# Attention and a Winograd-style FFN on 8 cores: one transposing transfer per query tile, one mask and one maximum for two heads, a wider stage order

**Profile.** How to read it: one execution, slowest core, us unless ns; L and a number is a source line. 1 busy time by engine, 2 the same in 40 slices (tenths; PEclk the granted TensorE clock), 3 DMA queues, 4 the chain that set the end, 5 groups by cost and what they waited for, 6 DMA issues and landing times.

```text
span 2481.2 us, 50486 instructions; the slowest of 8 cores (2454.9 to 2481.2 us)
## 1 busy us (share of the span) xinstructions
PE 2284.4 (92%) x16924; PEld 1353.2 (55%) x16924; DVE 1673.6 (67%) x3354; ACT 894.2 (36%) x2028; POOL 551.2 (22%) x677
## 2 busy tenths in 40 slices
PE   7789999997989878889889899999998999999998
PEld 6457667755647546566465574444443444444443
DVE  6568778877778567887778878422225767767775
ACT  4334434444444334344444433110113334334333
POOL 0113223322222122222222223322221111111111
PEclk9999999998989989999999999999999999999999
DMA  8247776676866347776656667577544565564462
GB/s 258 62 81 148 137 134 112 139 131 124 156 127 128 86 106 149 139 119 149 127 129 142 133 145 176 168 247 259 188 143 104 155 142 115 147 161 112 135 157 81
DMA packets 675008, 350.64 MB, mean 141 GB/s; under 512 B 577728, under 2 KB 627136, under 8 KB 673472
## 3 DMA queue, kind: packets, MB, share of 16 engines
q1 hardware_dynamic: 674752, 347.41, 61.0%
HBM read 137.56 MB, written 70.25 MB: 84 GB/s over the span
## 4 chain that ended last, share of the span: by engine, by line
PE 53%; DVE 15%; SPq 10%; issue 9%; DMA 9%; ACT 3%; POOL 2%; DVEq 1%; ACTq 0%; POOLq 0%
PE pb L877 23%; PE pb L787 8%; PE pb L804 7%; PE pb L772 7%; DMA x<-r_sb 4%; SPq L544 4%; DVE stats L1046 3%; DVE pb L1045 3%; SPq L540 2%; DVE wreg L1063 2%; PE pb L827 2%; PE pb L855 2%; PE pb L756 2%; POOL wreg L1524 2%; DMA r_sb<-phb 1%
## 5 line engine op out<-in xcount | busy, mean ns | idle before, releaser
L772 PE MATMUL pb<-xt,wreg 128*128 128x256 bf16 x5760 | 687.3, 277 | 67.3 <-DVE k_sb L983 54.2
L772 PEld LDWEIGHTS pb<-xt,wreg 128*128 128x128 bf16 x5760 | 551.8, 99 | 182.2 <-issue 103.6
L1524 POOL TENSOR_SCALAR wreg<-wreg,stats 128x384 bf16<-128x384 f32 (+2 forms) x512 | 370.6, 737 | 1065.0 <-DVE stats L1052 1060.4
L1340 ACT ACTIVATE wreg<-pb,stats 128x384 f32<-128x384 f32 (+2 forms) x512 | 286.9, 561 | 684.4 <-DVE stats L1046 681.4
L787 PE MATMUL pb<-wreg,xt 128*128 128x512 bf16 x1536 | 361.5, 390 | 36.6 <-DVE k_sb L983 27.9
L1063 DVE SCALAR_TENSOR_TENSOR wreg<-wreg,stats 128x384 bf16<-128x384 f32 (+2 forms) x512 | 321.9, 673 | 9.3 <-POOL wreg L1524 7.9
L1046 DVE TENSOR_REDUCE stats<-pb 128x1 f32<-128x384 f32 (+2 forms) x512 | 272.8, 533 | 54.5 <-DVE pb L1045 2.3
L787 PEld LDWEIGHTS pb<-wreg,xt 128*128 128x128 bf16 x1536 | 146.0, 100 | 221.4 <-issue 64.9
L1045 DVE TENSOR_TENSOR pb<-pb,wreg 128x256 f32<-128x256 f32 (+1 forms) x512 | 208.0, 406 | 43.6 <-PE pb L827 43.5
L1495 POOL TENSOR_TENSOR stats<-stats,cst_s 128x1 f32<-128x1 f32 (+1 forms) x97 | 58.7, 605 | 711.2 <-DVE stats L948 694.5
L877 PE MATMUL pb<-wreg,xt 128*128 128x512 bf16 (+1 forms) x972 | 213.8, 376 | 0.0
(11 more groups left out here) (104 smaller groups left out, 2475.7 us busy)
## 6 DMA issues: line engine op xcount, KB each, us to landing
x_sb<-x SPq DMA_DIRECT2D x64, 512.0 KB, 5.6
r_sb<-x SPq DMA_DIRECT2D x32, 512.0 KB, 4.4
x<-r_sb SPq DMA_DIRECT2D x32, 512.0 KB, 3.7
wreg<-x SPq DMA_DIRECT2D x32, 512.0 KB, 6.7
y<-wreg SPq DMA_DIRECT2D x64, 256.0 KB, 3.2
wreg<-wreg SPq DMA_TRANSPOSE x576, 2.9
trig<-o_sb SPq DMA_DIRECT2D x64, 128.0 KB, 2.0
sums<-o_sb SPq DMA_DIRECT2D x32, 256.0 KB, 3.2
```

Source lines behind the costliest of these rows:

```text
L772: t = e.matmul(bank[b][:, 0:256], a, r, start=(kc == 0 and i == 0), stop=(kc == 7 and i == 2))
L1340: e.activation(p32[:, u + c0:u + 384], bank[banks[e2]][:, c0:384], AF.Exp, bias=stats[:, col + e2:col + e2 + 1], scale=1.0, accum_out=stat ...
L1524: e.tensor_scalar(ph[:, h + c0:h + 384], p32[:, u + c0:u + 384], stats[:, col + 4 + e2:col + 5 + e2], 1.0, op0=ALU.mult, op1=ALU.mult).the ...
```

**Timings so far.**

| what | before |
|---|---|
| time, median of 3 | 2497.09 us |
| time of the profiled execution | 2482.74 us |
| its span, slowest core (8 cores: 2454.9 to 2481.2) | 2481.2 us |
| PE busy (all matmuls) | 2284.4 us, 92% |
| DVE busy | 1673.6 us, 67% |
| ACT busy | 894.2 us, 36% |
| POOL busy | 551.2 us, 22% |
| granted TensorE clock, mean of the slowest core | 0.970 |
| transposing transfers of the softmax | x576, 2.9 us to landing |

**Computes.**

```python
# x: [16, 2048, 1024] f32; 16 heads of 64, window 256
def layer(x, wq, wk, wv, wo, theta, phi, theta_noise, phi_noise):
    h = layernorm(x)
    q, k, v = (split_heads(h @ w.T) for w in (wq, wk, wv))      # blocks of 256 rows
    # each block of 256 queries sees its own 256 keys and the 256 before them
    s = q @ concat(k_before, k_own).T / 8
    s = where((ki >= qi + 1) & (ki <= qi + 256) & (key exists), s, -huge)
    x = x + layernorm((softmax(s) @ concat(v_before, v_own)) @ wo.T)
    h = layernorm(x)
    real, imag = h @ cos(theta + theta_noise), h @ sin(phi + phi_noise)
    return x + layernorm(sqrt(real**2 + imag**2))
```

**Modification.** Four parts.

1. The masks of the two heads are added by one VectorE instruction over two neighbouring PSUM banks, and both maxima are taken by one instruction. The score banks are allocated in pairs for that, and the mask is stored twice.
2. The high and low parts of a query tile lie side by side, and one transposing transfer takes all of them (12 tiles of 128, or 8 or 4 in the first block of a sequence) after both parts of both heads are ready. It was two transfers (four in the first block), the first of them after the high parts alone.
3. The list of side work gets more places between a load and its use, starts the first chunk together with the load of x, normalises x before the second chunk, and `attend_out` stands before the second `soft`.
4. The weight and sums loads of the FFN are spread over more output blocks, and `rows_parts(0)` begins two blocks sooner, with a place of its own for the high part.

```diff
     def trig_chunk(i):
-        return [("t_load", i), [], [], ("t_sum", i), ("t_sin", i), [("t_high", i, 0), ("t_quart", i, 0)],
-                [("t_low", i, 0), ("t_quart", i, 1)], [("t_store", i), ("t_quart", i, 2)], [],
-                ("t_high", i, 1), ("t_low", i, 1), ("s_store", i)]
+        return [("t_load", i), [], [], [], ("t_sum", i), [], ("t_sin", i), [], [("t_high", i, 0), ("t_quart", i, 0)],
+                ("t_quart", i, 1), [("t_low", i, 0), ("t_quart", i, 2)], ("t_store", i), [],
+                ("t_high", i, 1), [], ("t_low", i, 1), ("s_store", i)]
     def wo_chunk(k):
-        return [("wo_load", k), [], [], ("wo_high", k), ("wo_low", k), ("wo_store", k)]
+        return [("wo_load", k), [], [], [], [], ("wo_high", k), [], ("wo_low", k), ("wo_store", k)]
...
         if g + 2 < NB:
-            later += [("x_load", g + 2)] + [[]] * 3
-            for c in chunks[g * 24 // (NB - 2):(g + 1) * 24 // (NB - 2)]:
+            mine = chunks[g * 24 // (NB - 2):(g + 1) * 24 // (NB - 2)]
+            later += [[("x_load", g + 2), mine[0][0]]] + mine[0][1:]
+            later += x_norm(g + 2) + [[], ("xt_rows", g + 2)]
+            for c in mine[1:]:
                 later += c
-            later += x_norm(g + 2) + [[], ("xt_rows", g + 2)]
...
             nxt("soft", 0)
             go()
+            emit("attend_out", g, s)
             nxt("soft", 1)
             go()
-            emit("attend_out", g, s)
             go()
...
+    loads = {15: ("trig_load", 0, 0), 3: ("trig_load", 0, 1), 4: ("trig_load", 1, 0), 5: ("trig_load", 1, 1),
+             6: ("sums_load", 0, 0), 7: ("sums_load", 0, 1), 8: ("sums_load", 1, 0), 10: ("sums_load", 1, 1)}
...
-        rows = rows_parts(0) if b == LAST_O else []
+        if b == LAST_O - 2:
+            rows = rows_parts(0)
         for n, f in enumerate(o_steps(b)):
...
-            if n > 2:
+            if n % 3 == 2 or (n % 3 == 1 and b == LAST_O):
                 run(rows, 1)
...
             def soft(g, hp, qs):                      # sync_program
...
-                sp.wait_ge(po_prob.at(g, hp, qs, 1))
                 if g * HP + hp > 1:
                     sp.wait_ge(pe_av.at(*before(g, hp, 2)))
-                for block in range(2):
-                    if block:
-                        sp.wait_ge(ve_plo.at(g, hp, qs, 1))
-                    src, t0 = qs * 1536 + block * 768, qs * 12 + block * 6
-                    if c0 == 0:
-                        e.dma_start_transpose(out=to[:, t0:t0 + 6, :], in_=halves_of[:, src:src + 768]).then_inc(
-                            *landed(g, hp, qs).land(g, hp))
...
+                sp.wait_ge(po_prob.at(g, hp, qs, 1), ve_plo.at(g, hp, qs, 1))
+                e.dma_start_transpose(out=to[:, qs * 12:qs * 12 + n, :],
+                                      in_=halves_of[:, qs * 1536:qs * 1536 + n * 128]).then_inc(
+                    *landed(g, hp, qs).land(g, hp))
...
             def scores(g, hp, qs, banks):             # vector_program
...
-                for e2 in range(2):
-                    sc = bank[banks[e2]][:, c0:384]
-                    if c0 == 0:
-                        edge = bank[banks[e2]][:, 0:512].rearrange("p (a b) -> p a b", b=256)[:, :, 0:128]
-                        medge = mask.rearrange("p (a b) -> p a b", b=128)
...
-                    own(e.tensor_tensor(edge, edge, medge, ALU.add))
-                    e.tensor_reduce(stats[:, col + e2:col + e2 + 1], sc, axis=AX.X, op=ALU.max,
-                                    negate=True).then_inc(*ve_top.tick(g, hp, qs, e2))
+                pair = score_banks[(banks[0] - SB[0]) // 2][:].rearrange("p (e c) -> p e c", e=2)
+                sc = pair[:, :, c0:384]
+                if c0 == 0:
+                    edges = pair.rearrange("p e (a b) -> p e a b", b=256)[:, :, :, 0:128]
+                    own(e.tensor_tensor(edges, edges, mask2.rearrange("p e (a b) -> p e a b", b=128), ALU.add))
...
+                e.tensor_reduce(stats[:, col:col + 2], sc, axis=AX.X, op=ALU.max, negate=True).then_inc(
+                    *ve_top.tick(g, hp, qs))
...
             def scores(g, hp, qs, banks):             # scalar_program, the exponential
-                    ac.wait_ge(ve_top.at(g, hp, qs, e2))
+                    ac.wait_ge(ve_top.at(g, hp, qs))
```

More of the change, by code:

```diff
@@ L267, in work_order @@
     turn["banks"] = tuple(range(8))
+    loads = {15: ("trig_load", 0, 0), 3: ("trig_load", 0, 1), 4: ("trig_load", 1, 0), 5: ("trig_load", 1, 1),
+             6: ("sums_load", 0, 0), 7: ("sums_load", 0, 1), 8: ("sums_load", 1, 0), 10: ("sums_load", 1, 1)}
+    rows = []
     for b in O_LIST[2:]:
@@ L270, in work_order @@
             emit("a_load", 4)
-            emit("trig_load", 0)
         if 3 < b < LAST_O:
             emit("a_load", b + 1)
[L274 to L280, removed]
+        if b in loads:
+            emit(*loads[b])
+        if b == 9:
             emit("x_load", NB)
-        rows = rows_parts(0) if b == LAST_O else []
+        if b == LAST_O - 2:
+            rows = rows_parts(0)
         for n, f in enumerate(o_steps(b)):
@@ L340, in build @@
         stats = E(nc.sbuf_tensor("stats", [128, 180], F32))
-        bank = [E(nc.psum_tensor(f"pb{i}", [128, 512], F32)) for i in range(8)]
+        low_banks = [E(nc.psum_tensor(f"pb{i}", [128, 512], F32)) for i in range(2)]
+        score_banks = [E(nc.psum_tensor(f"ps{i}", [128, 1024], F32)) for i in range(2)]
+        high_banks = [E(nc.psum_tensor(f"pb{i}", [128, 512], F32)) for i in range(6, 8)]
+        bank = low_banks + [t[:, h * 512:(h + 1) * 512] for t in score_banks for h in range(2)] + high_banks
         def signal(name):
@@ L392, in build, with split, pt_tile @@
         pt = [pad[:, 9216 + i * 3072:12288 + i * 3072].rearrange("p (t c) -> p t c", c=128) for i in range(2)]
-        mask = pad[:, 15360:15616]
+        mask = pad[:, 15360:15872]
+        mask2 = mask.rearrange("p (e c) -> p e c", e=2)
         def unit(e2, qs):
             return (qs * 2 + e2) * 384
[L399 to L405, removed]
+        def split(g, e2, qs):
+            w = len(tiles(g, qs)) * 128
+            return qs * 1536 + e2 * w, qs * 1536 + (2 + e2) * w
+        def pt_tile(g, low, e2, qs, p):
+            n = len(tiles(g, qs))
+            return qs * 12 + (low * 2 + e2) * n + p - (3 - n)
         def before(g, hp, n):
@@ L423, in ao_place @@
         def ao_place(b):
-            return {0: 0, 1: 1}.get(b, 2 + b % 2)
+            return {0: 0, 1: 1, LAST_O - 1: 4}.get(b, 2 + b % 2)
         def ao_in(b):
-            if b == NB - 1:
+            if b == NB - 1 or ao_place(b) == 4:
                 return aoh[:], aol[:]
@@ L470, in s_rows, with s_high @@
             return xt_sb[1][:].bitcast(F32) if b == 0 else r_sb[:]
+        def s_high(b):
+            return xt_sb[0][:, 2048:4096] if b == 0 else obf
         def tail(b):
@@ L529, in soft @@
             def soft(g, hp, qs):
-                c0 = tiles(g, qs)[0] * 128
+                n = len(tiles(g, qs)) * 4
                 to, halves_of = pt[side(g, hp)], phl[side(g, hp)]
-                sp.wait_ge(po_prob.at(g, hp, qs, 1))
                 if g * HP + hp > 1:
                     sp.wait_ge(pe_av.at(*before(g, hp, 2)))
-                for block in range(2):
-                    if block:
-                        sp.wait_ge(ve_plo.at(g, hp, qs, 1))
-                    src, t0 = qs * 1536 + block * 768, qs * 12 + block * 6
-                    if c0 == 0:
-                        e.dma_start_transpose(out=to[:, t0:t0 + 6, :], in_=halves_of[:, src:src + 768]).then_inc(
-                            *landed(g, hp, qs).land(g, hp))
[L542 to L547, removed]
+                sp.wait_ge(po_prob.at(g, hp, qs, 1), ve_plo.at(g, hp, qs, 1))
+                e.dma_start_transpose(out=to[:, qs * 12:qs * 12 + n, :],
+                                      in_=halves_of[:, qs * 1536:qs * 1536 + n * 128]).then_inc(
+                    *landed(g, hp, qs).land(g, hp))
             def attend_out(g, s):
@@ L565, in a_load @@
                     sp.wait_ge(pe_v.at(NB - 1, 1, 3, 1))
+                elif b == LAST_O - 1:
+                    sp.wait_ge(pe_o.at(NB - 1, 1, 1))
                 else:
@@ L630, in r_load, with trig_load, sums_load @@
                 e.dma_start(out=r_sb[:, tt * 1024:(tt + 1) * 1024], in_=x_d[r0:r0 + 128, :]).then_inc(*d_r[tt].land(b))
-            def trig_load(r):
+            def trig_load(r, n):
                 sp.wait_ge(d_tout.now(), pe_v.at(NB - 1, 1, 3, 1) if r else pe_kq.at(Q_, NB - 1, 7))
-                for n in range(2):
-                    e.dma_start(out=wreg[1 + r][:, n * 8192:(n + 1) * 8192], in_=trig_d[r, n]).then_inc(*d_trig[r].land())
-            def sums_load(r):
+                e.dma_start(out=wreg[1 + r][:, n * 8192:(n + 1) * 8192], in_=trig_d[r, n]).then_inc(*d_trig[r].land())
+            def sums_load(r, n):
                 sp.wait_ge(d_tout.now(), pe_av.at(NB - 1, 7))
```

(61 more changed lines are left out.)

14 lines of the change are left out of this document (7 added, 7 removed).

**Forecast.** TensorE was taken to bound the kernel, busy 92% of the span. Terms of 60 us (waits on VectorE), 12 us (clock) and 8 us (projections to FFN) sum to 80 us: 2497 - 80 = 2417 us, range 2370 to 2475.

**Effect.** The edit cost 0.65% of the run time.

The changed kernel takes 2507.05 us (median of 20 runs) beside 2497.8 us of the kernel before (median of 20 runs). The ratio is 1.0065, 95% interval 1.0041 to 1.0088: slower by 0.65%, with 2417 us forecast.

What follows compares the result with a forecast made beforehand.

Steps and rivals of the forecast that it cites:

- the wider side list takes load latency out of VectorE's and ScalarE's queues: In attention's side work: more places before use keep load waits out of both queues; no size of its own given.
- Half of the 121 us of TensorE's waits on VectorE would go, 60 us.: In attention: TensorE's three waits on VectorE, 54.2 + 38.7 + 27.9 = 121 us, were expected to fall by 60 us.
- The merged mask and maximum: about 82 us less work for VectorE.: In the softmax: two instructions fewer in each of 256 query tiles, about 160 ns fixed cost each, spare VectorE 82 us.
- this delay hidden: In the softmax: the first head's exponential starts about 0.6 us later, which the lead of two head pairs should hide.
- The single transfer: little gain: In SyncE's queue: one transfer saves about 1.2 us per tile, but TensorE hardly waits for these (5.6 us).
- the strongest risk: At the matmul with v: the transfer lands too late, 0.3 us in 256 tiles, taking back 77 us; about 2534 us.
- 12 us from a higher clock: In the stretch with most idle time: fewer gaps raise the granted clock from 0.93, worth 12 us.
- 8 us between projections and FFN: Between projections and FFN: the earlier FFN rows save most of the short wait there, 8 us.

**Why the prediction was wrong.**

The measured outcome is a ratio of 1.0065 to the kernel before, 0.65% slower: 2507 us where 2417 us was forecast. The main cause is the new list of side work (loads, stores and conversions of weights, one entry of the list at each place between the attention steps). With only that list put back the kernel takes 2426 us, 0.978 of the kernel before, so the list costs 2.8% (1 - 0.9781 / 1.0065), and the rest of the change gains 2.2%.

- **The step that failed: "the wider side list takes load latency out of VectorE's and ScalarE's queues".** It did the opposite. ScalarE's waits for a weight store rose from 21.9 to 54.1 us, and the waits for the chunks' loads from 42.2 to 73.3 us. The number of places between a load and its use was counted, but not what stands between them in the queue of SyncE, which issues all transfers in order. The store of a chunk (a slice of the weights) that falls right behind the first softmax transfer of a head pair is issued late, 4 us after its data are ready in the case read, since that transfer waits for VectorE; ScalarE meanwhile stands at the copy that overwrites the stored buffer (7.66 us), its copy of v stands behind, VectorE waits for that, TensorE for VectorE (6.68 us). In the changed kernel six of 16 such stores stand there, with 7.6 to 9.2 us each. With the old list put back and one empty place more in it, nothing else, the time was 2505.5 us instead of 2426 us. With the chunks short as before but still in the new order it was 2574 us, and 2468.7 us when they stood at the old places. The Trainium skill's page "DMA: Bandwidth & Descriptors", section "Anatomy of one DMA — SWDGE (gpsimd) path", says that semaphore waits are served on the issuing sequencer before dispatch; the late store in the trace agrees. The second part of the cost is the order itself: a block's second chunk is now loaded behind the transfers of the normalised x, and with the chunks at the old places attention still ends 50.6 us later than with the old list. That the chunks' wider spacing is worth anything by itself isn't shown: in the new order the kernel takes 1.0065 of the kernel before with the long chunks and 1.033 with the short ones, but the short ones put nine stores instead of six behind that transfer, and at the old places they take 0.992.
- **Half of the 121 us of TensorE's waits on VectorE would go, 60 us.** The three waits, for k at the matmuls for q and k, for the attention output, and for k at those for v, went from 54.2, 38.7 and 27.9 us to 28.2, 6.9 and 30.6 us, 55 us less in all. That this is near the forecast is luck: at the same matmuls the waits for q rose from 13.1 to 39.0 us and those for v from 7.9 to 55.6 us, and the total of the attention phase rose from 145 to 178 us (mean of the cores). With the list put back that total is 114 us, but the two waits for k are 96.5 us (82.1 before), so what the change takes from VectorE did not shorten them. Only the wait for the attention output fell as argued; it is absent also with the list put back, and stays at 39.5 us with the merge alone, so it belongs to the earlier place of `attend_out`, which was not timed by itself.
- **The merged mask and maximum: about 82 us less work for VectorE.** The work was somewhat less than that: the merge alone took VectorE's busy time from 1673.6 to 1607.4 us, 66 us, though the two merged instructions are spared 0.31 us per query tile, close to the estimate. Its worth was wrong: alone on the kernel before it gives a ratio of 1.0003. ScalarE gets both heads at once and later, so VectorE stands longer at its copies, 290 instead of 211 us. The forecast called this delay hidden; it eats the gain. In the changed kernel its worth isn't settled: without it the ratio is 1.0177 (1.0084 to 1.0269), with it 1.0065 (1.0041 to 1.0088).
- **The single transfer: little gain, and as the strongest risk 77 us lost.** Both wrong. With two transfers again the changed kernel takes 1.024 instead of 1.0065 of the kernel before, so it is worth 1.7%. TensorE's wait for it stayed at about 5 us, as read from the row. What the forecast left out is the queue of the other transfers: with two transfers per tile the waits of VectorE and ScalarE for the chunks' loads are 99.9 us, with one 73.3 us.
- **12 us from a higher clock.** The granted clock of the stretch from 700 to 1000 us stayed at 0.93, as the gaps did not shrink. With the list put back, where TensorE's waits did shrink, it is 0.96, so the direction was right and its condition was not met.
- **8 us between projections and FFN.** Right: the gap of 10.3 us became 0.3 us, 10 us saved.

What stays open: no run put the normalisation of x back behind the second chunk alone, so that the 50.6 us belong to the load behind the transfers of x is read from traces. The load of x together with the first chunk has no part in them, as x was loaded by itself in that run; what this joint load costs in the changed kernel wasn't measured.

**What to carry to other kernels.**

When one engine issues all transfers in order, the distance between a load and its use is measured in what stands in that queue before it, above all in the transfers that wait for another engine. A list of side work should be laid over the cycle of the main work, and each store and load checked for the step it falls behind; here one empty place, in a single run, was worth 3%. An engine's saved busy time counts only when the engine that it feeds isn't started later for it.

**What the runs showed of the hardware.**

- A VectorE instruction over two neighbouring PSUM banks costs the same per column as one in a single bank: 690 ns for two heads' mask where one head's took 423 ns, and 958 ns for both maxima where one took 558 ns. The merged instructions save 156 and 158 ns beside two single ones.
- A transposing transfer of 12 tiles from SBUF to SBUF holds SyncE for a median of 1.44 us and lands after 3.9 us; one of 6 tiles takes 1.21 and 2.9 us. Two of the small ones cost 1 us more of the queue than one large one.
